# Row sums, identity and every fifth low part on GpSimd in a four-layer graph network on one core

## The chip, the cores and the metric

One core of one Trainium2 chip runs the whole program. The metric is the time of one execution on the device in microseconds (us), the median of 3 runs. An engine is called by its name in the profile: PE (matmuls), PEld (the same engine's weight loads), DVE (VectorE), ACT (ScalarE), POOL (GpSimd), SP (the queue that issues the big transfers).

## What is computed

Four layers of a graph network work on 4096 nodes with 128 features and one 4096x4096 matrix `adj`. Cut to what matters (`_layernorm` and a residual close every layer, weights and biases are small):

```python
def gnn0(x):                       # three rounds, the last one only up to v
    u = x
    for r in range(3):
        v = mlp(adj @ u, uv weights)
        u = mlp(adj @ v, vu weights)
    return v
x = layernorm(x + gnn0(x))
A = adj + eye; d = A.sum(axis=1) ** -0.5
x = layernorm(x + (d[:, None] * A * d[None, :] @ x) @ W1.T + b1)
x = layernorm(x + relu(d[:, None] * A * d[None, :] @ (x @ W2) + b2))
x = layernorm(x + (adj.T @ x) / adj.sum(axis=0)[:, None])
```

So `adj` (64 MB) is multiplied eight times: five times for the first layer, once for each of the other three. The row sums of `adj` are needed for `d`, the column sums for the last layer, and the identity is added to `adj` for the two convolutions.

## The kernel before, in words

`adj` is cut into 8x8 blocks of 512x512. A **load** brings one block (1 MB) from memory into one of the four slots of `raw` by one transfer on SP. Half a load, 128 partitions x 1024 columns, is a **granule** g. Each granule is split for a product of nearly full float32 accuracy in a one-pass format: ACT makes the high part, `mat_hi = raw` rounded (semaphore `hi_done`), DVE makes the low part, `mat_lo = raw - mat_hi` (line 469, semaphore `lo_done`). Both parts have five slots, so granule g uses slot g % 5 and can be split only when granule g-5 has been used for the last time (`FREED`). PE then does six matmuls of 512 columns for each **use** of a granule: for each of its two strips `mat_hi x u_hi`, `mat_lo x u_hi`, `mat_hi x u_lo` (lines 723 to 725), accumulated in `acc` or `part`.

There are eight **sweeps**, one for each product: 0 to 3 are `MLP_U`, 4 is `MLP_LAST`, 5 is `CONV_1`, 6 is `CONV_2`, 7 is `HYPER` (the transposed matrix). `visits` writes their order out by hand, and lets a block that is in the buffer serve the next sweep too where it can. So the stage of sweep 0 has 128 granules and 176 uses, each of the stages of sweeps 1 to 5 has 80 granules and 128 uses, that of sweep 6 has 80 granules and 80 uses, that of sweep 7 has 128 granules and 128 uses. Every engine's program is written out in that order: for each use t, DVE first does the steps of the **tails** that are due (`VECTOR_PLACES`: taking a finished output out of PSUM, the layer norm, the next operand), then the low parts of the granules that come free at t (`granules_at`).

`granule` of DVE has two more duties before the change:

- In sweeps 0 to 3 it adds the two 512-column strips of each of the 128 counted granules into `row_sums` (line 475, 256 instructions, a chain by the semaphore `row_added`). ACT gets the column sums as a by-product of its copy.
- For the eight diagonal blocks of sweep 5 and the eight of sweep 6 it adds the identity into the four diagonal squares of `raw` (line 483, 16 instructions of 4x128 columns, one load ahead). ACT may not make the high part before that (`diagonal_added`).

SP may overwrite a slot of `raw` when both low parts of the load that stood there are done and, if it was counted, its row sums too. POOL sets `row_sums` to zero at the start and issues the eight stores of the output in sweep 7, and does nothing else.

Of the kernel before, what the change touches and what calls it, by code (L numbers as in the profile page):

```python
# [7 lines left out]
P = 128  # L8
BLOCK = 512
BLOCKS = NODES // BLOCK  # L10
TILES = BLOCK // P
NODE_TILES = NODES // P
HALVES = 2
GRANULE_TILES = TILES // HALVES
GRANULE = GRANULE_TILES * BLOCK
RAW_SLOTS = 4
SPLIT_SLOTS = 5
ACC_BANKS = 4
PART_BANKS = 2

# [7 lines left out]
MLP_U, MLP_LAST, CONV_1, CONV_2, HYPER = range(5)  # L28
KINDS = [MLP_U, MLP_U, MLP_U, MLP_U, MLP_LAST, CONV_1, CONV_2, HYPER]
SWEEPS = len(KINDS)  # L30
FIRST_NORMED = BLOCKS * KINDS.index(MLP_LAST)
FIRST_HYPER = BLOCKS * KINDS.index(HYPER)
# [57 lines left out]
LOADS, ORDER = [], []  # L90
# [18 lines left out]
TAILS = [Tail(n, s, i, KINDS[s], done, (s, i, False) in SPAN) for n, (done, s, i) in enumerate(_ends)]  # L109
# [17 lines left out]
def is_counted(g):  # L127
    load, half = LOADS[g // HALVES], g % HALVES
    if load.phase >= COUNTING_SWEEPS:
        return False  # L130
    if load.i // 2 == load.j // 2:
        return load.phase == 2 * (load.j % 2) + half
    lower = load.i > load.j
    return load.phase == (0 if lower else 1) + 2 * ((load.i + load.j) % 2)
# [6 lines left out]
def adds_before(g):  # L141
    return GRANULE_TILES * sum(c < g for c in COUNTED)

def is_diagonal(load):
    return load.i == load.j and KINDS[load.phase] in (CONV_1, CONV_2)

DIAGONALS = [n for n, load in enumerate(LOADS) if is_diagonal(load)]

# [22 lines left out]
END = len(USES) + 12  # L174
# [6 lines left out]
def granules_at(t):  # L181

    return [g for g in range(GRANULES) if (FREED[g - SPLIT_SLOTS] if g >= SPLIT_SLOTS else -1) == t]

# [11 lines left out]
def gnn_stack(nc, stream, weights, mlp_biases, row_biases, constants, out):  # L196
    f32, f32r = mybir.dt.float32, mybir.dt.float32r
    ALU, ACT, AX = mybir.AluOpType, mybir.ActivationFunctionType, mybir.AxisListType

    ctx = ExitStack()  # L200
    with ctx:
# [6 lines left out]
        def sem(name):  # L208
            return ctx.enter_context(nc.semaphore(name))

        raw = sb("raw", [P, RAW_SLOTS, TILES * BLOCK])
# [55 lines left out]
        ones_set = sem("ones_set")  # L267
        hi_done = sem("hi_done")
        lo_done = sem("lo_done")
        use_done = sem("use_done")  # L270
        row_added = sem("row_added")
        diagonal_added = sem("diagonal_added")
# [26 lines left out]
        def cols(block):  # L299
            return slice(block * BLOCK, (block + 1) * BLOCK)  # L300
# [4 lines left out]
        def split_slot(g):  # L305
            return g % SPLIT_SLOTS

        def raw_of(g):
            start = (g % HALVES) * GRANULE
            return raw[:, g // HALVES % RAW_SLOTS, start:start + GRANULE]  # L310

        def over_tiles(row):
            return row.unsqueeze(1).to_broadcast([P, TILES, FEATURES])
# [4 lines left out]
        def wait_evacuated(engine, tail):  # L318
# [4 lines left out]
            else:  # L323
                engine.wait_ge(evacuated_by_act, evacuations(tail))

        CONSTANTS = 16 * (3 + 3)
        block = ctx.enter_context(nc.Block())

        @block.sync
        def _(sp):  # L330
            for n, load in enumerate(LOADS):
                if n < BLOCKS:

                    sp.dma_start(x_res[:, cols(n)],
                                 stream[X_T + n // TILES, :, cols(n % TILES)]).then_inc(x_loaded[n], 16)
                if n == X_RES_LOAD:
                    sp.wait_ge(x_natural, BLOCKS)
                    for k in range(X_T):
                        sp.dma_start(x_res[:, k * TILES * BLOCK:(k + 1) * TILES * BLOCK],
                                     stream[k, :, :]).then_inc(x_res_loaded, 16)  # L340
                if n >= RAW_SLOTS:
                    gone = HALVES * (n - RAW_SLOTS + 1)
                    sp.wait_ge(lo_done, gone)
                    if is_counted(gone - 1) or is_counted(gone - 2):
                        sp.wait_ge(row_added, adds_before(gone) + 1)
                where = (ADJ if KINDS[load.phase] == HYPER else ADJ_T) + load.i * BLOCKS + load.j
                sp.dma_start(raw[:, n % RAW_SLOTS, :], stream[where, :, :]).then_inc(raw_loaded[n % RAW_SLOTS], 16)

        @block.gpsimd
        def _(pool):  # L350
            nc.gpsimd.memset(ones[:], 1.0).then_inc(ones_set, 1)
            nc.gpsimd.memset(row_sums[:], 0.0).then_inc(row_added, 1)
            for tail in TAILS[FIRST_HYPER:]:
                pool.wait_ge(normed, tail.n - FIRST_NORMED + 1)
                pool.dma_start(out[tail.i, :, :], x_res[:, cols(tail.i)]).then_inc(out_stored, 16)
            pool.wait_ge(out_stored, 16 * BLOCKS)

        @block.scalar
# [98 lines left out]
        def _(dve):  # L457
# [7 lines left out]
                dve.wait_ge(vector_step, step_count[0])  # L465

            def granule(g):
                dve.wait_ge(hi_done, g + 1)
                nc.vector.tensor_tensor(mat_lo[:, split_slot(g), :], raw_of(g),  # L469
                                        mat_hi[:, split_slot(g), :].bitcast(f32), ALU.subtract).then_inc(lo_done, 1)  # L470
                if is_counted(g):
                    here = cols(LOADS[g // HALVES].i)
                    for t in range(GRANULE_TILES):
                        dve.wait_ge(row_added, adds_before(g) + t + 1)
                        nc.vector.tensor_tensor(row_sums[:, here], row_sums[:, here],  # L475
                                                raw_of(g)[:, t * BLOCK:(t + 1) * BLOCK],
                                                ALU.add).then_inc(row_added, 1)
                following = g // HALVES + 1
                if g % HALVES == 0 and following in DIAGONALS:
                    slot = following % RAW_SLOTS  # L480
                    dve.wait_ge(raw_loaded[slot], 16 * (following // RAW_SLOTS + 1))
                    squares = raw[:, slot, :].rearrange("p (s n) -> p s n", n=P)[:, 0:TILES * TILES:TILES + 1, :]
                    nc.vector.tensor_tensor(squares, squares, over_tiles(ident[:]),  # L483
                                            ALU.add).then_inc(diagonal_added, 1)

            def split_x(c):
                dve.wait_ge(x_hi_ready, c + 1)
# [138 lines left out]
        def _(pe):  # L626
# [70 lines left out]
            for t, use in enumerate(USES):  # L697
                if t % HALVES == 0 and HALVES <= t < HALVES * (BLOCKS - 1):
                    first_operand(t // HALVES + 1)
                own = use.sweep == PHASE_OF[t]  # L700
                if use.first and own:
                    n = TAIL[use.sweep, use.i].n
                    if n >= ACC_BANKS:
                        wait_evacuated(pe, TAILS[n - ACC_BANKS])
                elif use.first:
                    wait_part_free(PART[use.sweep, use.i].n)
                if use.sweep == 0:
                    pe.wait_ge(x_split, order_of(0).index(use.j) + 1)
                else:
                    pe.wait_ge(u_ready, TAIL[use.sweep - 1, use.j].n + 1)  # L710
                if FIRST_USE[use.granule] == t:
                    pe.wait_ge(lo_done, use.granule + 1)
                if own:
                    target = acc[TAIL[use.sweep, use.i].n % ACC_BANKS]
                else:
                    target = part[PART[use.sweep, use.i].n % PART_BANKS]
                high, low = u_hi[use.sweep % 2], u_lo[use.sweep % 2]
                for k in range(GRANULE_TILES):
                    jt = use.j * TILES + (use.granule % HALVES) * GRANULE_TILES + k
                    start, stop = use.first and k == 0, use.last and k == GRANULE_TILES - 1  # L720
                    strip = slice(k * BLOCK, (k + 1) * BLOCK)
                    hi, lo = mat_hi[:, split_slot(use.granule), strip], mat_lo[:, split_slot(use.granule), strip]
                    nc.tensor.matmul(target[:], high[:, tile(jt)], hi, start=start, stop=False)  # L723
                    nc.tensor.matmul(target[:], high[:, tile(jt)], lo, start=False, stop=False)  # L724
                    done = nc.tensor.matmul(target[:], low[:, tile(jt)], hi, start=False, stop=stop)  # L725
                done.then_inc(use_done, 1)
                for tail, step in steps_at(t, TENSOR_PLACES):
                    tail_step(tail, step)
                    if tail is DEGREE_TAIL:
                        third = {"dense2": 0, "dense3": 11, "natural": 22}[step]  # L730
                        sum_degrees(third, 10 if step == "natural" else 11)
# [36 lines left out]
```

## Time and profile before

| | us |
|---|---|
| median of 3 runs (1644.82 to 1645.56) | 1645.21 |
| the profiled execution's own time | 1641.68 |
| its span, from the first to the last instruction | 1639.6 |

| engine | busy us | share of the span |
|---|---|---|
| PE | 1563.4 | 95% |
| PEld | 1252.2 | 76% |
| DVE | 1260.7 | 77% |
| ACT | 935.7 | 57% |
| POOL | 8.2 | 1% |

The mean granted clock of PE is 0.989 of full speed. A busy share is an average over the eight sweeps, which have different limits; matmuls overlap, so a PE that is always "busy" still has a count of matmuls per microsecond that tells more. Windows of the trace are cut where a sweep's first matmul of lines 723 to 725 stands: each use is six of them, so the sweeps begin at 11.5, 280.8, 480.8, 685.5, 896.5, 1102.3, 1294.7 and 1435.3 us.

### The profile page before, as it was taken

Reading aid. Unit: us, or ns where it says so; the run is one execution under the profiler, and the core shown is the slowest. Engines: PE = TensorE matmul, PEld = TensorE weight load, DVE = VectorE, ACT = ScalarE, POOL = GpSimd, SP = SyncE. Lnnn points to the kernel's source line nnn. Section 1 sums busy time; section 2 is a strip of 40 time slices with the busy share of each in tenths; the row PEclk is TensorE's granted clock in tenths of the full one; section 3 lists DMA queues with packets and bytes.
Section 4 is the critical chain, followed back from the end, with each engine's and each line's share of the span. In section 5 each row is a group of like instructions: output and inputs, shape, how many; then the busy total and the mean of one; then the engine's idle time right before and its main releaser. Section 6 shows DMA issues by size and latency. Waiting matters only on the chain. (4 is left out here: it accounts for less than half of the span.)

```text
span 1639.6 us, 19326 instructions
## 1 busy us (share of the span) xinstructions
PE 1563.4 (95%) x6896; PEld 1252.2 (76%) x6896; DVE 1260.7 (77%) x1885; ACT 935.7 (57%) x1427; POOL 8.2 (1%) x14
## 2 busy tenths in 40 slices
PE   7999999999999999989999899998999988999997
PEld 6788888688876788768888678886888766777775
DVE  6887767777667677676774876669776699999997
ACT  5765655656555565555553555545455555676664
POOL 0000000000000000000000000000000000000000
PEclk9999999999999999999999999999999999999999
DMA  9976665756555555555654556656565677899995
GB/s 345 350 284 246 231 216 192 285 205 211 203 205 206 201 209 211 198 211 198 217 205 168 205 180 216 218 205 239 200 231 206 221 284 263 322 353 356 358 360 200
DMA packets 56172, 394.20 MB, mean 240 GB/s; under 512 B 6416, under 2 KB 7056, under 8 KB 8720
## 3 DMA queue, kind: packets, MB, share of 16 engines
q1 hardware_dynamic: 54432, 390.09, 65.6%
q0 software_dynamic: 640, 2.10, 0.3%
q8 instruction: 57, 0.93, 0.2%
q10 hardware_dynamic: 1008, 0.79, 0.1%
q14 instruction: 35, 0.29, 0.1%
HBM read 390.86 MB, written 2.10 MB: 240 GB/s over the span
## 5 line engine op out<-in xcount | busy, mean ns | idle before, releaser
L469 DVE TENSOR_TENSOR mat_lo<-raw,mat_hi 128x1024 fp32r<-128x1024 f32 x736 | 884.5, 1221 | 331.6 <-ACT mat_hi L368 241.6
L368 ACT ACTIVATE mat_hi<-raw 128x1024 fp32r<-128x1024 f32 x608 | 625.8, 1054 | 329.9 <-PE part L725 219.1
L723 PE MATMUL acc<-mat_hi,u_hi 128*128 128x512 f32 x1472 | 613.7, 417 | 32.6 <-DVE mat_lo L469 27.1
L725 PE MATMUL acc<-mat_hi,u_lo 128*128 128x512 f32 x1472 | 576.6, 392 | 0.0
L724 PE MATMUL acc<-mat_lo,u_hi 128*128 128x512 f32 x1472 | 576.3, 392 | 0.0
L723 PEld LDWEIGHTS acc<-mat_hi,u_hi 128*128 128x128 f32 x1472 | 278.5, 189 | 124.5 <-issue 66.9
L724 PEld LDWEIGHTS acc<-mat_lo,u_hi 128*128 128x128 f32 x1472 | 278.8, 189 | 67.5 <-issue 15.7
L725 PEld LDWEIGHTS acc<-mat_hi,u_lo 128*128 128x128 f32 x1472 | 277.9, 189 | 59.7
L723 PE MATMUL part<-mat_hi,u_hi 128*128 128x512 f32 x576 | 227.6, 395 | 7.0 <-DVE u_lo L572 7.0
L725 PE MATMUL part<-mat_hi,u_lo 128*128 128x512 f32 x576 | 225.9, 392 | 0.0
L724 PE MATMUL part<-mat_lo,u_hi 128*128 128x512 f32 x576 | 225.7, 392 | 0.0
L372 ACT ACTIVATE mat_hi<-raw 128x512 fp32r<-128x512 f32 x256 | 159.2, 623 | 101.0 <-PE part L725 86.6
L475 DVE TENSOR_TENSOR row_sums<-row_sums,raw 128x512 f32<-128x512 f32 x256 | 176.3, 689 | 4.4
L723 PEld LDWEIGHTS part<-mat_hi,u_hi 128*128 128x128 f32 x576 | 108.9, 189 | 31.3 <-issue 8.8
L724 PEld LDWEIGHTS part<-mat_lo,u_hi 128*128 128x128 f32 x576 | 108.9, 189 | 23.3 <-issue 1.0
L725 PEld LDWEIGHTS part<-mat_hi,u_lo 128*128 128x128 f32 x576 | 109.1, 189 | 22.8
L634 PE MATMUL tail<-act_t,w 128*128 128x512 f32 x144 | 78.0, 627 | 13.2 <-ACT act_t L412 13.1
L412 ACT ACTIVATE act_t<-out_t,b_mlp 128x512 f32<-128x512 f32 x24 | 17.3, 723 | 65.6 <-DVE out_t L501 65.6
L412 ACT ACTIVATE act_t<-tail,b_mlp 128x512 f32<-128x512 f32 x72 | 48.6, 676 | 2.8 <-PE tail L634 2.7
L372 ACT ACTIVATION_READ_ACCUMULATOR mat_hi<-raw 128x1 f32 x256 | 47.8, 187 | 0.0
L644 PEld LDWEIGHTS tail<-w,act_t 128*128 128x128 f32 x320 | 41.7, 191 | 6.4 <-ACT act_t L412 3.4
L634 PEld LDWEIGHTS tail<-act_t,w 128*128 128x128 f32 x144 | 27.1, 198 | 25.1 <-ACT act_t L412 18.2
(67 smaller groups left out, 475.4 us busy)
## 6 DMA issues: line engine op xcount, KB each, us to landing
raw<-stream SPq DMA_DIRECT2D x368, 1024.0 KB, 5.0
x_res<-stream SPq DMA_DIRECT2D x8, 256.0 KB, 9.6
x_res<-stream SPq DMA_DIRECT2D x2, 1024.0 KB, 9.9
out_blocks<-x_res POOLq DMA_DIRECT2D x8, 256.0 KB, 4.0
w<-weights ACTq DMA_DIRECT2D x1, 448.0 KB, 7.6
b_rows<-row_biases ACTq DMA_DIRECT2D x3, 64.0 KB, 7.3
w<-weights ACTq DMA_DIRECT2D x1, 64.0 KB, 5.4
ident<-constants ACTq DMA_DIRECT2D x1, 64.0 KB, 7.4
```

Source lines behind the costliest of these rows:

```text
L368: nc.scalar.activation(mat_hi[:, split_slot(g), :], raw_of(g), ACT.Copy).then_inc(hi_done, 1)
L372: done = nc.scalar.activation(mat_hi[:, split_slot(g), t * BLOCK:(t + 1) * BLOCK], raw_of(g)[:, t * BLOCK:(t + 1) * BLOCK], ACT.Copy, accu ...
L412: nc.scalar.activation(act_t[n % 2][:], source[:], ACT.Prelu, bias=b_mlp[:, bias:bias + 1], alpha=LEAK).then_inc(act_ready[k], 1)
L469: nc.vector.tensor_tensor(mat_lo[:, split_slot(g), :], raw_of(g), mat_hi[:, split_slot(g), :].bitcast(f32), ALU.subtract).then_inc(lo_done, 1)
L475: nc.vector.tensor_tensor(row_sums[:, here], row_sums[:, here], raw_of(g)[:, t * BLOCK:(t + 1) * BLOCK], ALU.add).then_inc(row_added, 1)
L634: nc.tensor.matmul(where[:], w[:, (tail.sweep % 2) * 3 + k, :], act_t[n % 2][:], start=True, stop=True).then_inc(dense_done[k - 1], 1)
L644: done = nc.tensor.matmul(where[:, tile(c)], act_t[n % 2][:, tile(c)], w[:, layer, :], start=True, stop=True)
L723: nc.tensor.matmul(target[:], high[:, tile(jt)], hi, start=start, stop=False)
L724: nc.tensor.matmul(target[:], high[:, tile(jt)], lo, start=False, stop=False)
L725: done = nc.tensor.matmul(target[:], low[:, tile(jt)], hi, start=False, stop=stop)
```

## The change

POOL gets a program in the same order t as the other engines. It makes the row sums in sweeps 0 to 3, it adds the identity at the granule itself (before: one load ahead, on DVE), and from sweep 5 on it makes the low part of each granule with g % 5 == 4: 16 of 80 in the stage of sweep 5, 16 of 80 in that of sweep 6, 26 of 128 in that of sweep 7. These signal `pool_lo_done`; PE and SP wait for the semaphore of whichever engine made the low part (`wait_low`). The stores of the output stand in POOL's program where their normalise step is due.

```diff
+def low_on_pool(g):
+    return LOADS[g // HALVES].phase >= KINDS.index(CONV_1) and g % POOL_SHARE == POOL_SHARE - 1
+def lows_before(g):
+    return sum(low_on_pool(q) == low_on_pool(g) for q in range(g))
...
+        def wait_low(engine, g):
+            engine.wait_ge(pool_lo_done if low_on_pool(g) else lo_done, lows_before(g) + 1)
...
-                    sp.wait_ge(lo_done, gone)
+                    wait_low(sp, gone - 2)
+                    wait_low(sp, gone - 1)
...
+            def granule(g):                                   # POOL
+                load = g // HALVES
+                if g % HALVES == 0 and load in DIAGONALS or is_counted(g):
+                    pool.wait_ge(raw_loaded[load % RAW_SLOTS], 16 * (load // RAW_SLOTS + 1))
+                if g % HALVES == 0 and load in DIAGONALS:
...
+                    nc.gpsimd.tensor_tensor(diagonal_squares(load), diagonal_squares(load), over_tiles(ident[:]),
+                                            ALU.add).then_inc(diagonal_added, 1)
+                if is_counted(g):
+                    here = cols(LOADS[load].i)
+                    for t in range(GRANULE_TILES):
+                        pool.wait_ge(row_added, adds_before(g) + t + 1)
+                        nc.gpsimd.tensor_tensor(row_sums[:, here], row_sums[:, here],
+                                                raw_of(g)[:, t * BLOCK:(t + 1) * BLOCK],
+                                                ALU.add).then_inc(row_added, 1)
+                if low_on_pool(g):
+                    pool.wait_ge(hi_done, g + 1)
+                    nc.gpsimd.tensor_tensor(mat_lo[:, split_slot(g), :], raw_of(g),
+                                            mat_hi[:, split_slot(g), :].bitcast(f32),
+                                            ALU.subtract).then_inc(pool_lo_done, 1)
+            for t in range(-1, END):
+                for g in granules_at(t):
+                    granule(g)
+                for tail in TAILS[FIRST_HYPER:]:
+                    if tail.done + VECTOR_PLACES[HYPER]["normalise"] == t:
+                        pool.wait_ge(normed, tail.n - FIRST_NORMED + 1)
+                        pool.dma_start(out[tail.i, :, :], x_res[:, cols(tail.i)]).then_inc(out_stored, 16)
...
             def granule(g):                                   # DVE
+                if low_on_pool(g):
+                    return
                 dve.wait_ge(hi_done, g + 1)
...
-                if is_counted(g):
-                    ...                                       # the two adds into row_sums
-                if g % HALVES == 0 and following in DIAGONALS:
-                    ...                                       # the add of the identity
...
-                    pe.wait_ge(lo_done, use.granule + 1)
+                    wait_low(pe, use.granule)
```

This is the whole of POOL's queue before:

```order
L761 ISA
L761 MEMSET const-float32-0.0 128x1
L761 MEMSET const-float32-1.0 128x1
L761 MEMSET const-bfloat16-1.0 128x1
L761 MEMSET const-uint8-127 128x1
L349 UNCONDITIONAL_BRANCH
L351 MEMSET ones 128x1
L352 MEMSET row_sums 128x4096
L355 DMA out_blocks<-x_res 128x512 x8
```

And this is POOL's queue in the changed kernel from the row sums into sweep 5 (its line 387 is the row sum, 381 the identity, 392 the low part):

```order
L387 TENSOR_TENSOR row_sums<-row_sums,raw 128x512 x256
L381 TENSOR_TENSOR raw<-raw,ident 128x4x128
L392 TENSOR_TENSOR mat_lo<-raw,mat_hi 128x1024
L381 TENSOR_TENSOR raw<-raw,ident 128x4x128
L392 TENSOR_TENSOR mat_lo<-raw,mat_hi 128x1024
L381 TENSOR_TENSOR raw<-raw,ident 128x4x128
L392 TENSOR_TENSOR mat_lo<-raw,mat_hi 128x1024
L381 TENSOR_TENSOR raw<-raw,ident 128x4x128 x2
L392 TENSOR_TENSOR mat_lo<-raw,mat_hi 128x1024 x5
```

POOL's queue has gained 256 row sums, 16 identities and 58 low parts.

The second place is in DVE's queue in the middle of the stage of sweep 6. Before, from the statistics of one tail to the normalising of its output (469 is the low part, 483 the identity):

```order
L536 BN_STATS stats<-sum_n 128x6 x4
L538 MEMSET wait_carrier 128x1
L540 BN_AGGR moments<-stats 128x2 x4
L542 TENSOR_SCALAR var_eps<-moments 128x4
L469 TENSOR_TENSOR mat_lo<-raw,mat_hi 128x1024
L483 TENSOR_TENSOR raw<-raw,ident 128x4x128
L469 TENSOR_TENSOR mat_lo<-raw,mat_hi 128x1024
L546 RECIPROCAL inv_root<-root 128x4
L548 SCALAR_TENSOR_TENSOR newton<-var_eps,inv_root 128x4
L551 SCALAR_TENSOR_TENSOR better_root<-root,newton 128x4
L554 RECIPROCAL rstd<-better_root 128x4
```

The same place in the changed kernel, where line 518 is DVE's low part:

```order
L571 BN_STATS stats<-sum_n 128x6 x4
L573 MEMSET wait_carrier 128x1
L575 BN_AGGR moments<-stats 128x2 x4
L577 TENSOR_SCALAR var_eps<-moments 128x4
L518 TENSOR_TENSOR mat_lo<-raw,mat_hi 128x1024
L581 RECIPROCAL inv_root<-root 128x4
L583 SCALAR_TENSOR_TENSOR newton<-var_eps,inv_root 128x4
L586 SCALAR_TENSOR_TENSOR better_root<-root,newton 128x4
L589 RECIPROCAL rstd<-better_root 128x4
```

One low part and the identity have left this stretch of DVE's queue for POOL's; the rest stands in the same order.

## Rows read from the trace of the kernel before

**Rows 1.** Windows by sweep: the window, its length, each engine's busy us, clock, DMA.

```profile
core 0: us, PE busy (x) PEld busy (x) DVE busy (x) ACT busy (x) POOL busy (x), PEclk, DMA share, GB/s
0.00:280.00 280.00, 270.94 (x1205) 220.13 (x1206) 207.02 (x212) 172.06 (x277) 3.75 (x6) 1.00 0.73 266
280.00:480.00 200.00, 196.31 (x866) 157.19 (x865) 144.65 (x157) 114.07 (x210) 0.00 (x0) 1.00 0.62 222
...
1102.00:1295.00 193.00, 185.60 (x839) 152.46 (x838) 146.73 (x312) 96.37 (x129) 0.00 (x0) 0.99 0.61 218
1295.00:1435.00 140.00, 122.33 (x535) 93.39 (x534) 137.97 (x283) 84.03 (x99) 0.00 (x0) 1.00 0.79 287
1435.00:1628.00 193.00, 183.65 (x801) 145.00 (x800) 179.08 (x305) 131.48 (x143) 3.93 (x7) 1.00 0.91 343
```

**Rows 2.** Waits in sweeps 1 to 4 (280 to 1102 us): total, times, longest.

```profile
DVE mat_lo L469 <- ACT mat_hi L368: 157.4, 115, 5.6
ACT mat_hi L368 <- PE part L725: 141.5, 96, 3.6
```

**Rows 3.** Waits in the stage of sweep 6 (1295 to 1435 us).

```profile
PEld acc L723 <- issue: 25.1, 28, 2.0
...
PE acc L723 <- DVE mat_lo L469: 13.6, 15, 1.6
```

**Rows 4.** DVE's groups, stage of sweep 6: count, busy us, mean ns, idle before.

```profile
L469 DVE TENSOR_TENSOR mat_lo<-raw,mat_hi 128x1024 fp32r<-128x1024 f32 x79 | 93.5, 1216 | 0.1
...
L531 DVE SCALAR_TENSOR_TENSOR sum_n<-sum_n,x_res 128x512 f32<-128x512 f32 x7 | 4.8, 692 | 0.2
L567 DVE TENSOR_TENSOR u_lo<-x_res,u_hi 128x512 fp32r<-128x512 f32 x7 | 4.8, 684 | 0.0
...
L483 DVE TENSOR_TENSOR raw<-raw,ident 128x512 f32<-128x512 f32 x6 | 4.1, 685 | 0.0
```

**Rows 5.** Timeline of DVE in sweep 6: start, us, instruction.

```profile
1320.57 1.22 DVE L469 TENSOR_TENSOR mat_lo<-raw,mat_hi 128x1024 fp32r<-128x1024 f32 x1
1321.70 0.87 DVE L536 BATCH_NORM_STATS2 stats<-sum_n 128x6 f32<-128x128 f32 x4
```

**Rows 6.** Windows as in group 1: early in sweep 0, and six rows of sweep 7.

```profile
60.00:120.00 60.00, 60.00 (x266) 48.54 (x265) 49.63 (x49) 44.40 (x66) 0.00 (x0) 1.00 0.86 316
1476.35:1621.49 145.14, 138.00 (x601) 109.05 (x601) 135.03 (x229) 99.90 (x108) 3.39 (x6) 1.00 0.94 354
```

**Rows 7.** Timeline of POOL in sweep 7: the first and seventh store.

```profile
1476.35 0.68 POOL L355 DMA_DIRECT2D out_blocks<-x_res  x1 [1472.07 <-DVE x_res L558]
...
1621.49 0.54 POOL L355 DMA_DIRECT2D out_blocks<-x_res  x1 [23.78 <-DVE x_res L558]
```

**Rows 8.** Waits in six rows of sweep 7 (1476.35 to 1621.49 us).

```profile
ACT mat_hi L368 <- DMA raw<-stream: 33.6, 32, 2.9
...
DVE mat_lo L469 <- ACT mat_hi L368: 7.9, 11, 1.3
PE acc L723 <- DVE mat_lo L469: 7.1, 12, 0.8
```

**Rows 9.** Timeline of POOL at the start: its only long instruction.

```profile
0.77 3.51 POOL L352 MEMSET row_sums<- 128x4096 f32 x1
```

**Rows 10.** The costliest groups, whole span, shapes apart: DVE's two-operand forms.

```profile
L469 DVE TENSOR_TENSOR mat_lo<-raw,mat_hi 128x1024 fp32r<-128x1024 f32 x736 | 884.5, 1221 | 331.6 <-ACT mat_hi L368 241.6 <-ACT mat_hi L372 84.7
...
L475 DVE TENSOR_TENSOR row_sums<-row_sums,raw 128x512 f32<-128x512 f32 x256 | 176.3, 689 | 4.4
...
L501 DVE TENSOR_TENSOR out_t<-acc,partial 128x512 f32<-128x512 f32 x36 | 24.7, 687 | 4.4 <-PE acc L725 4.3
```

More of the change, by code:

```diff
@@ L17 @@
 SPLIT_SLOTS = 5
+POOL_SHARE = 5
 ACC_BANKS = 4
@@ L269, in gnn_stack @@
         lo_done = sem("lo_done")
+        pool_lo_done = sem("pool_lo_done")
         use_done = sem("use_done")
@@ L324, in wait_evacuated, with diagonal_squares @@
                 engine.wait_ge(evacuated_by_act, evacuations(tail))
+        def wait_low(engine, g):
+            engine.wait_ge(pool_lo_done if low_on_pool(g) else lo_done, lows_before(g) + 1)
+        def diagonal_squares(load):
+            squares = raw[:, load % RAW_SLOTS, :].rearrange("p (s n) -> p s n", n=P)
+            return squares[:, 0:TILES * TILES:TILES + 1, :]
         CONSTANTS = 16 * (3 + 3)
@@ L352, in _ @@
             nc.gpsimd.memset(row_sums[:], 0.0).then_inc(row_added, 1)
-            for tail in TAILS[FIRST_HYPER:]:
-                pool.wait_ge(normed, tail.n - FIRST_NORMED + 1)
-                pool.dma_start(out[tail.i, :, :], x_res[:, cols(tail.i)]).then_inc(out_stored, 16)
+            def granule(g):
[3 more added lines that the diff above has]
+                if g % HALVES == 0 and load in DIAGONALS:
+                    if load == DIAGONALS[0]:
+                        pool.wait_ge(constants_loaded, CONSTANTS)
+                    nc.gpsimd.tensor_tensor(diagonal_squares(load), diagonal_squares(load), over_tiles(ident[:]),
[19 more added lines that the diff above has]
+                        pool.dma_start(out[tail.i, :, :], x_res[:, cols(tail.i)]).then_inc(out_stored, 16)
             pool.wait_ge(out_stored, 16 * BLOCKS)
@@ L470, in granule @@
                                         mat_hi[:, split_slot(g), :].bitcast(f32), ALU.subtract).then_inc(lo_done, 1)
-                if is_counted(g):
[L472 to L478, printed above, removed]
-                if g % HALVES == 0 and following in DIAGONALS:
[L480 to L484, printed above, removed]
             def split_x(c):
```

## The prediction

> **What bounds the kernel now.** I read the windows by sweep first, because one busy share for the whole span hides that the sweeps have different limits. In the stage of sweep 1, PE is busy 196.31 of 200 us and DVE 144.65; sweeps 2 to 4 look the same [rows 1]. The waits say who paces whom there: ACT waits for PE to give back a split slot (141.5 us), and DVE waits for ACT (157.4 us) [rows 2]. So PE is the limit in sweeps 0 to 4, and nothing that DVE does there is late. In sweep 5, PE is busy 185.60 of 193 and DVE 146.73: still PE's [rows 1].
>
> In sweep 6 it turns. DVE is busy 137.97 of 140 us, PE 122.33 with only 535 matmuls [rows 1]. PE waits 13.6 us for DVE's low part, its weight load another 25.1 us with no releaser shown, and DVE's low parts have 0.1 us of idle time before 79 of them [rows 3, 4]. Each granule is used once here, so a low part is needed for every six matmuls, and the tails stand in the same queue. DVE is the bound.
>
> In sweep 7, the stores of two neighbouring output rows are (1621.49 - 1476.35) / 6 = 24.19 us apart [rows 7]. Over those six rows the DMA share is 0.94 at 354 GB/s, ACT waits 33.6 us for transfers, DVE is busy 135.03 of 145.14, and PE waits for DVE 7.1 us [rows 6, 8]. Memory is the bound, and DVE has 10.1 us to spare in 145, or 7%: next to the bound, not far below it.
>
> **What the change takes from DVE.** A low part's record is 1.22 us, but the next instruction starts 1321.70 - 1320.57 = 1.13 us after it, so 1.13 is what it costs DVE [rows 5]. Stage by stage:
> - Sweeps 0 to 3: 256 row sums of 0.689 us [rows 10], at most 176 us. They lie in stages where DVE is not the limit, so this is worth nothing by itself; the cover is the roughly 55 us in 200 in which DVE waits for ACT [rows 1, 2].
> - Sweep 5: 16 x 1.13 = 18 us and eight identities; also under PE, worth 0 to 2 us.
> - Sweep 6: 16 x 1.13 = 18.1, and eight identities of 0.6 (a record of 0.685 [rows 4] less the same overlap of 0.09) = 4.8, together 22.9 us. DVE's own work falls from 138.0 to 115.1 us.
> - Sweep 7: 26 x 1.13 = 29 us, behind the transfers; in the six rows measured, 19.2 x 1.13 = 21.7, so 135.0 becomes 113.3.
>
> **What it puts on POOL.** No row shows a two-operand instruction on POOL. The nearest is its memset of 4096 columns in 3.51 us, 0.857 ns a column [rows 9]. One pass at that rate over 1024 columns is 0.88 us, the lower end. Three passes, two operands read and one result written one after the other, are 2.63 us, the upper end. DVE's two sizes give 1221 - 689 = 532 ns for 512 columns, and a fixed part of 157 ns [rows 10]. I take two passes (two reads, the write beside them) and that fixed part: 2 x 0.88 + 0.16 = 1.9 us for a low part, and 1.0 us for a row sum or an identity; nearer to the upper end, because two operands must come in. The GPSIMD Engine Reference of the Trainium skill, "Elementwise — side-by-side cycle accounting", measures 4497 ns for an add of 2048 float32 columns on GpSimd, 1.96 times VectorE; an estimate from it is 2.25 us for 1024, and the sum below would come out some 6 us higher. No run here shows it.
>
> POOL's load by my value: sweep 6 has 16 x 1.9 + 8 x 1.0 = 38.4 us in 140, six rows of sweep 7 have 19.2 x 1.9 = 36.5 us in 145, sweeps 1 to 3 each 64 x 1.0 = 64 in 200. It is far from full, even at the upper end. What is late next if POOL is slow is the slot of `raw` (SP waits for both low parts and the row sums) and PE's own wait for granule g % 5 == 4; a low part of 1.9 in place of 1.2 us is later by 0.7 us, which is less than a use of six matmuls. On POOL itself, a store of sweep 7 queues between low parts and costs 0.54 us of issue [rows 7]. The moved identity starts only when POOL has passed the low part ahead of it; ACT then waits up to 1.9 + 1.0 us for it, 16 times, with up to five split slots of work already made ahead. I put that at nothing in sweep 5, and into the uncertainty of sweep 6.
>
> **What POOL takes from DVE.** This is the term that decides. POOL's new instructions read two operands from SBUF, as DVE's low part does, and it works at the same time. Call s the share of POOL's time that DVE loses. Its ends are 0 (side by side, no hindrance) and 1 (every us of POOL stops DVE). The trace has no POOL work beside DVE, only that DVE takes 689 ns for two operands from SBUF and 687 ns with one from PSUM [rows 10], which shows no slow second operand for DVE alone. If an instruction of POOL and one of DVE with two SBUF operands cannot run together, then s is DVE's share of such work: low parts 93.5, line 531 4.8, line 567 4.8, identities 4.1 [rows 4], 107.2 of 138.0 us or 0.78. I take s = 0.8. Break-even in sweep 6 is 115.1 + 38.4 s = 138.0, so s = 0.6.
>
> SBUF — State Buffer of the Trainium skill, "Who interferes with whom", states that a VectorE instruction with two SBUF inputs and a GpSimd instruction that reads SBUF share a read interface, and that the one which comes second waits until the first has ended. By that rule s is near my 0.8; without it s is 0. No row of the kernel before can show it, as POOL reads nothing there.
>
> **The sum**, with s = 0.8:
> - Sweeps 0 to 4: DVE in a 200 us stage goes from 144.65 to about 144.65 - 64 x 0.6 + 0.8 x 64 = 157 us. It still waits; 0 us.
> - Sweep 5: 146.7 - 22.9 + 0.8 x 38.4 = 154.5 us of 193; mostly hidden. But PE waited for DVE's tails there and those get later by up to one POOL instruction: +1 us.
> - Sweep 6: 115.1 + 0.8 x 38.4 = 145.8 us against 138.0, and DVE sets the end: +8 us.
> - Sweep 7: 113.3 + 0.8 x 36.5 = 142.5 of 145.14 us; the transfers still bound it, but DVE's spare time falls from 10.1 to 2.6 us and slots of `raw` come free later: +2 us.
> Together +11 us on the profiled execution's 1641.7, so 1652.7. The median of the runs lies 3.5 us above that execution: **1656 us**.
>
> **The rivals.**
> - *DVE and POOL don't hinder each other (s = 0).* DVE in sweep 6 falls to 115 us and PE becomes the limit: its 535 matmuls at 60 / 266 = 0.2256 us [rows 6] take 120.7 us, and the 40 MB of its loads at 354 GB/s 118.5 us. The stage takes about 121 instead of 140: -19 us. Sweep 7 stays with memory, -2; sweep 5 gains -2, the tails of sweeps 0 to 4 -1. Together -24: 1621 us. For it speaks that sweep 6 is so clearly DVE's; against it, that it needs s well below 0.6 at once with a short POOL instruction. It decides for faster wherever s times POOL's price in sweep 6 is below 22.9 us.
> - *Full exclusion with the dear POOL instruction (s = 1, 2.63 us).* Sweep 6: 115.1 + 16 x 2.63 + 8 x 1.4 = 168 us, +30. Sweep 7: 113.3 + 19.2 x 2.63 = 163.8 against 145.1 in six rows of eight, +25 in all; sweep 5 +4. 1704 us.
> - *A wash.* With s near 0.6, or a POOL instruction of 1.4 us at s = 0.8, sweep 6 stays at 140 us and nothing else moves: 1645 us.
>
> **How the numbers follow.** The forecast, some exclusion, has 0.44 with its own range of 1649 to 1672 (a price of 1.6 to 2.25 us and s from 0.7 to 0.9). No hindrance has 0.33, 1615 to 1641. The dear case has 0.10, above 1672. The wash has 0.13. The ends of s are likelier than its middle, as such a conflict is there or isn't; that I give it more than half is a choice, for DVE's time in sweep 6 is 78% of the exposed kind. A measurement of this kernel tells about 0.2% (3.3 us) from no change. Slower: 0.44 less a little at its near edge, plus 0.10, gives 0.52; faster 0.35; same 0.13. To leave out 2 in 10, the range takes in the forecast, nearly all of the no-hindrance case and part of the dear one: 1618 to 1680.
>
> **What the profile after would show.** In sweep 6, DVE's low parts on 128x1024: a mean of 1.22 us means s = 0; one clearly above it, or gaps before them that end with a POOL instruction, means exclusion. POOL's low part has its own row: 1.9 expected. PE's matmuls in sweep 6 span 148 us by my sum, 121 by the rival. In sweeps 0 to 4 the windows keep their lengths within 1 us. Six rows of sweep 7 take 145 to 147 us. The prediction is wrong if DVE runs untouched beside POOL, if POOL's price is off by more than half, or if row sums on POOL hold slots of `raw` in sweeps 0 to 3 and PE runs dry where I put 0.

## The result and the profile after

The changed kernel takes 1674.88 us (median of 4 runs, 1673.35 to 1679.61) against 1645.38 us before (4 runs): **ratio 1.019, 95% interval 1.017 to 1.021**, 29.5 us slower. The direction was forecast, the size was not: +11 us forecast, and 1674.88 us lies above the 1649 to 1672 us of the forecast itself, though inside the whole range, which took in the dear case too. The profiled execution has a span of 1673.1 us where it was 1639.6, +33.5.

The windows by sweep answer to [rows 1], cut at the same places of the program:

```profile
core 0: us, PE busy (x) PEld busy (x) DVE busy (x) ACT busy (x) POOL busy (x), PEclk, DMA share, GB/s
282.00:481.00 199.00, 195.70 (x864) 156.84 (x863) 133.43 (x94) 113.38 (x208) 117.92 (x64) 1.00 0.62 221
...
1097.00:1295.00 198.00, 188.45 (x831) 154.22 (x831) 136.52 (x284) 96.33 (x127) 58.19 (x24) 0.97 0.60 211
1295.00:1452.00 157.00, 130.48 (x539) 97.60 (x537) 151.94 (x265) 87.56 (x103) 58.99 (x23) 0.96 0.75 264
1452.00:1661.00 209.00, 185.28 (x796) 146.17 (x797) 182.75 (x279) 130.16 (x140) 85.29 (x32) 0.98 0.86 313
```

From the first matmul of a sweep to that of the next, to a tenth: sweeps 0 to 4 together 1090.8 before, 1084.5 after (-6.3); sweep 5 192.4 and 198.6 (+6.2); sweep 6 140.7 and 156.7 (+16.0); sweep 7 192.7 and 209.4 (+16.7). In sweep 7, the DMA share fell from 0.91 to 0.86 while DVE is busy only 182.75 of 209 us: neither memory nor DVE is full there any more.

POOL's own instructions, and DVE's low part, in the costliest groups (busy us, mean ns of one, then idle before and its releasers):

```profile
L518 DVE TENSOR_TENSOR mat_lo<-raw,mat_hi 128x1024 fp32r<-128x1024 f32 x678 | 993.4, 1489 | 387.1 <-ACT mat_hi L415 281.2
...
L387 POOL TENSOR_TENSOR row_sums<-row_sums,raw 128x512 f32<-128x512 f32 x256 | 471.0, 1840 | 388.4 <-DMA raw<-stream 368.8
...
L392 POOL TENSOR_TENSOR mat_lo<-raw,mat_hi 128x1024 fp32r<-128x1024 f32 x58 | 175.0, 3018 | 345.0 <-ACT mat_hi L415 345.0
...
L381 POOL TENSOR_TENSOR raw<-raw,ident 128x512 f32<-128x512 f32 x16 | 30.2, 1893 | 214.9 <-DMA raw<-stream 214.9
```

DVE's low part, 1221 ns in [rows 10], is 1489 on average. Duration by line (min/median/max) tells a price from a wait:

```profile
L387 POOL TENSOR_TENSOR row_sums<-row_sums,raw x256: 1266/2092/2368, 8.4 to 862.4; 128x512 f32<-128x512 f32 x128
...
L392 POOL TENSOR_TENSOR mat_lo<-raw,mat_hi x58: 2371/2586/8130, 1092.4 to 1655.2; 128x1024 fp32r<-128x1024 f32 x58
...
L381 POOL TENSOR_TENSOR raw<-raw,ident x16: 1281/2196/2292, 1075.2 to 1419.3; 128x512 f32<-128x512 f32 x16
...
L518 DVE TENSOR_TENSOR mat_lo<-raw,mat_hi x678: 1193/1225/3431, 10.0 to 1656.4; 128x1024 fp32r<-128x1024 f32 x170
```

DVE's median is 1225 ns (1221 before); single instructions became up to 2.2 us longer, nearly a whole instruction of POOL. Undisturbed, POOL takes 1.27 us for 512 columns and 2.37 to 2.40 for 1024. How the two meet stands in the timelines of sweep 7 (start, us, instruction; DVE, POOL and PE apart):

```profile
1546.16 6.89 DVE L518 TENSOR_TENSOR mat_lo<-raw,mat_hi 128x1024 fp32r<-128x1024 f32 x6
...
1574.83 10.18 DVE L518 TENSOR_TENSOR mat_lo<-raw,mat_hi 128x1024 fp32r<-128x1024 f32 x5
```

```profile
1546.54 0.56 POOL L402 DMA_DIRECT2D out_blocks<-x_res  x1 [6.74 <-DVE x_res L593]
1547.12 8.13 POOL L392 TENSOR_TENSOR mat_lo<-raw,mat_hi 128x1024 fp32r<-128x1024 f32 x1
...
1575.22 0.56 POOL L402 DMA_DIRECT2D out_blocks<-x_res  x1 [5.42 <-DVE x_res L593]
1575.80 2.52 POOL L392 TENSOR_TENSOR mat_lo<-raw,mat_hi 128x1024 fp32r<-128x1024 f32 x1
1581.46 2.47 POOL L392 TENSOR_TENSOR mat_lo<-raw,mat_hi 128x1024 fp32r<-128x1024 f32 x1 [3.15 <-ACT mat_hi L415]
```

```profile
1555.39 0.77 PE L758 MATMUL acc<-mat_hi,u_hi 128*128 128x512 f32 x1 [4.90 <-POOL mat_lo L392]
```

Two outcomes of one meeting. At 1574.83 five low parts on DVE take 10.18 us, where a run of five took 5.7: POOL's two subtractions (2.52 + 2.47) came in between and DVE stood still. At 1546.16 six low parts run through in 6.89 us, as fast as ever, and POOL's subtraction, begun 1 us into the run, ends only at 1555.25, 2.2 us after the run. It was behind DVE for the whole run, and PE, which takes the granules in order, stood still for 4.90 us. The waits in the whole of sweep 7, before (1435 to 1628 us) and after (1452 to 1661 us):

```profile
ACT mat_hi L368 <- DMA raw<-stream: 40.7, 38, 2.9
...
PE acc L723 <- DVE mat_lo L469: 9.2, 16, 0.8
...
ACT mat_hi L368 <- PE acc L725: 1.9, 5, 0.8
```

```profile
ACT mat_hi L415 <- DMA raw<-stream: 35.1, 34, 2.5
...
POOL out_blocks L402 <- DVE x_res L593: 27.4, 7, 6.7
...
ACT mat_hi L415 <- PE acc L760: 17.6, 22, 6.7
PE acc L758 <- DVE mat_lo L518: 14.4, 15, 2.0
...
PE acc L758 <- POOL mat_lo L392: 10.3, 6, 4.9
```

### The profile page after: what moved, and what is told of

Same layout as the page of the kernel before. It is cut to its first block, busy times and chain, and to the rows that moved or that the text cites. A ratio compares the mean times of both kernels' runs of the same rounds, so it can differ in the third digit from the quotient of the medians.

```text
span 1673.1 us, 19741 instructions
## 1 busy us (share of the span) xinstructions
PE 1572.9 (94%) x6896; PEld 1258.8 (75%) x6896; DVE 1232.5 (74%) x1555; ACT 939.0 (56%) x1427; POOL 684.2 (41%) x344
## 4 chain that ended last, share of the span: by engine, by line
PE 70%; DVE 18%; ACT 4%; issue 3%; DMA 3%; POOL 2%; ACTq 0%; DVEq 0%; SPq 0%
PE acc L758 14%; PE acc L759 13%; PE acc L760 13%; DVE mat_lo L518 10%; PE part L758 8%; PE part L760 8%; PE part L759 8%; PE tail L669 4%; ACT mat_hi L415 3%; DMA raw<-stream 3%; PE tail L679 2%; POOL mat_lo L392 2%; DVE x_res L593 1%; DVE sum_n L560 1%; DVE stats L571 1%
## 5 line engine op out<-in xcount | busy, mean ns | idle before, releaser
L518 DVE TENSOR_TENSOR mat_lo<-raw,mat_hi 128x1024 fp32r<-128x1024 f32 x678 | 993.4, 1489 | 387.1 <-ACT mat_hi L415 281.2
L387 POOL TENSOR_TENSOR row_sums<-row_sums,raw 128x512 f32<-128x512 f32 x256 | 471.0, 1840 | 388.4 <-DMA raw<-stream 368.8
L392 POOL TENSOR_TENSOR mat_lo<-raw,mat_hi 128x1024 fp32r<-128x1024 f32 x58 | 175.0, 3018 | 345.0 <-ACT mat_hi L415 345.0
L381 POOL TENSOR_TENSOR raw<-raw,ident 128x512 f32<-128x512 f32 x16 | 30.2, 1893 | 214.9 <-DMA raw<-stream 214.9
L459 ACT ACTIVATE act_t<-out_t,b_mlp 128x512 f32<-128x512 f32 x24 | 17.3, 723 | 60.2 <-DVE out_t L536 60.2
L459 ACT ACTIVATE act_t<-tail,b_mlp 128x512 f32<-128x512 f32 x72 | 48.5, 675 | 2.6 <-PE tail L669 2.5
```

The costliest lines, as they stand in the source:

```text
L381: nc.gpsimd.tensor_tensor(diagonal_squares(load), diagonal_squares(load), over_tiles(ident[:]), ALU.add).then_inc(diagonal_added, 1)
L387: nc.gpsimd.tensor_tensor(row_sums[:, here], row_sums[:, here], raw_of(g)[:, t * BLOCK:(t + 1) * BLOCK], ALU.add).then_inc(row_added, 1)
L392: nc.gpsimd.tensor_tensor(mat_lo[:, split_slot(g), :], raw_of(g), mat_hi[:, split_slot(g), :].bitcast(f32), ALU.subtract).then_inc(pool_lo ...
L459: nc.scalar.activation(act_t[n % 2][:], source[:], ACT.Prelu, bias=b_mlp[:, bias:bias + 1], alpha=LEAK).then_inc(act_ready[k], 1)
```

## Experiments

Theory A: an instruction of POOL that reads SBUF and one of DVE that reads two operands from it exclude each other, and that costs time where DVE sets the pace. Theory C came with the trace above: where DVE has time to spare, the cost is that a part comes late, on either engine. The rivals: POOL's work as such, the wait for the moved identity, and one loss that sweeps 6 and 7 share.

**The parts of the change, one at a time.** First the row sums alone: `low_on_pool` returns False, and the identity goes back to DVE.

```diff
 def low_on_pool(g):
-    return LOADS[g // HALVES].phase >= KINDS.index(CONV_1) and g % POOL_SHARE == POOL_SHARE - 1
+    return False
```

> Of the change only the row sums stand on POOL; all low parts and the identities stay on DVE. Theory A (POOL and DVE exclude each other, and it costs only where DVE sets the pace, sweep 6, or where PE waits for a part made on POOL): DVE's low parts in sweeps 0 to 3 still grow to a mean near 1.57 us, and the time is 0 to 6 us below the kernel before (1639 to 1645 us), since the changed kernel reached sweep 5 5.6 us earlier. Theory B (any POOL work beside DVE costs PE time through late low parts or held raw slots, in every sweep): 5 us or more above it.

Measured: 1640.26 us, ratio 0.9972 (0.9961 to 0.9982): 3.5 us faster. DVE's low parts in sweeps 0 to 3 have means of 1.54 to 1.60 us. DVE's groups in sweeps 1 to 4 of this kernel:

```profile
L512 DVE TENSOR_TENSOR mat_lo<-raw,mat_hi 128x1024 fp32r<-128x1024 f32 x321 | 468.4, 1473 | 262.1 <-ACT mat_hi L410 177.5 <-ACT mat_hi L414 83.1
```

There, exclusion is plain and free: DVE still stands idle for 262 us, nearly all of it until ACT has made a high part, and ACT waits for PE. Theory A stands, B falls.

Second, the low parts alone (row sums and identities on DVE as before).

> Of the change only every fifth low part from sweep 5 on stands on POOL; row sums and identities stay on DVE. Theory A: nearly the whole loss is here, 25 to 35 us above the kernel before (1670 to 1680 us), and DVE's low parts in sweep 6 have a mean near 1.55 us. Theory B, or a loss that comes mostly from the identity (ACT waited 18.5 us for it in the changed kernel): under 20 us above.

Measured: 1675.03 us, ratio 1.019 (1.017 to 1.021), +31.3 us; DVE's low part in sweep 6 has a mean of 1.49 us, a little less than the 1.55 expected (in the changed kernel, with POOL's identities too, it is 1.59). The loss is here.

Third, the identities alone.

> Of the change only the 16 identities stand on POOL, at their own load in place of one load ahead. Theory A: a POOL identity of 1.28 us takes the port for longer than the 0.6 us that DVE saves, but not by much: 0 to 4 us above the kernel before. The rival, that ACT's wait for the late identity is a large part of the loss: 8 us or more above.

Measured: 1645.25 us, ratio 1.001 (1.0001 to 1.0019), +1.5 us, though ACT waits 9.8 us for POOL's identity in sweeps 5 and 6. The identity alone is small. Beside the low parts it may be more: sweep 5 is 2.5 us longer with the low parts alone, 0.3 with the identities alone, 6.2 with both. This is one profile of each, and the clock differs between them as well (see the point on the granted clock below).

Fourth and fifth, the low parts in one sweep only (below for sweep 6; for sweep 7 the line has `>= KINDS.index(HYPER)`):

```diff
-    return LOADS[g // HALVES].phase >= KINDS.index(CONV_1) and g % POOL_SHARE == POOL_SHARE - 1
+    return LOADS[g // HALVES].phase == KINDS.index(CONV_2) and g % POOL_SHARE == POOL_SHARE - 1
```

> Every fifth low part on POOL in sweep 6 alone (16 of them). There DVE sets the pace. By busy time with the measured price: DVE 138 - 18 + 0.8 x 16 x 2.39 = 151 us, 12 us above the kernel before. If the lateness of single low parts adds to it as in sweep 7: 16 us or more. If sweeps 6 and 7 share one loss because a slow sweep 6 also starts sweep 7 late in its transfers, the sum of this and of the kernel with sweep 7 alone (+14 us) exceeds the +31 us of both together.

> Every fifth low part on POOL in sweep 7 alone (26 of them), all else as before. Sweep 7 was bound by the transfers, and DVE had 7% to spare. Theory A in the form of my prediction (only DVE's busy time counts): 0 to 3 us above the kernel before. Theory C (the order of the port counts: POOL's low part comes up to 8 us late behind a run of DVE's, and PE, which takes granules in order, waits for it): 12 to 20 us above, with PE waiting for POOL's low part about 10 us and again as much for DVE's.

Measured: sweep 6 alone 1658.06 us, ratio 1.0091 (1.0075 to 1.0107), +14.4 us; sweep 7 alone 1657.81 us, ratio 1.008 (1.0063 to 1.0097), +14.1 us. Together 28.5 of the 31.3 us, which leaves about what sweep 5 grew: the losses add. For sweep 6, +14.4 lies between the 12 of busy time alone and the 16 of added lateness. The sweep grew by 13.5 us (154.2 for 140.7): DVE's busy time by 9.9, its idle time by 3.6. So busy time is most of it, and its 12 was reached with a share of 0.8, where DVE's instructions became 24.7 us longer, two thirds of the 38.2 us that 16 subtractions take undisturbed. For sweep 7, busy time said at most 3 us (6.5 with POOL's measured price) and lateness 12 to 20, with waits of PE for POOL of about 10 us: 14.1 and 11.2 were measured, so busy time falls and lateness fits. The trace has both signs of it, POOL's range of durations and PE's waits:

```profile
L378 POOL TENSOR_TENSOR mat_lo<-raw,mat_hi x26: 2380/2514/7613, 1432.4 to 1639.4; 128x1024 fp32r<-128x1024 f32 x26
...
  PE acc L756: 11.2, 7
```

**The disputed cost by itself.** Three kernels keep all the work of the kernel before where it was and give POOL 58 extra instructions, at the places of the low parts that the change moves. Nobody waits for them; only the stores of the output stand behind them in POOL's queue.

```diff
+                    if LOADS[g // HALVES].phase >= KINDS.index(CONV_1) and g % 5 == 4:
+                        pool.wait_ge(hi_done, g + 1)
+                        pool.wait_ge(extra_done, extra)
+                        nc.gpsimd.tensor_tensor(row_sums[:, 0:1024], row_sums[:, 1024:2048], row_sums[:, 2048:3072],
+                                                ALU.subtract).then_inc(extra_done, 1)
+                        extra += 1
```

The other two have `nc.gpsimd.tensor_copy(row_sums[:, 0:2048], row_sums[:, 2048:4096])` and `nc.gpsimd.memset(row_sums[:, 0:2784], 0.0)` in its place.

> The kernel before with 58 additional POOL subtractions of 128x1024 columns, two operands read from and one written to the row sums' tile after its last use, each at the place of a low part that the change moves; nobody waits for them, DVE keeps all its work, so the result is unchanged. Theory A (exclusion between instructions that each read two operands from SBUF): DVE's low parts become longer by whole multiples up to 2.4 us, and the time is 40 to 80 us above the kernel before: sweep 6 +28, six rows of sweep 7 from 135 to 172 us of DVE. The rival (the loss came from waits for POOL's results, not from the port): no change within 3 us.

> As the kernel with 58 additional subtractions, but each is a copy of 2048 columns: one operand read. If any read of POOL excludes a two-operand instruction of DVE: DVE's low parts grow by up to the copy's own time (about 1.8 us if a column costs what the memset's does), 20 to 60 us above the kernel before. If only POOL's second operand collides: as before within 3 us.

> As the kernel with 58 additional subtractions, but each is a memset of 2784 columns, near 2.4 us on POOL, which reads nothing. If what is shared is the way by which SBUF is read: DVE's rows stay at 1.22 us, time as before within 3 us. If POOL's work as such, or its writes, disturbs DVE: as with the subtractions, 40 us or more above.

Measured: two operands 1723.83 us, ratio 1.0485 (1.0468 to 1.0503), +80 us; one operand 1697.32 us, 1.033 (1.0314 to 1.0345), +53.5 us; write only 1644.76 us, 1.0003 (0.9992 to 1.0015). POOL's instruction in the three traces:

```profile
L361 POOL TENSOR_TENSOR row_sums<-row_sums x58: 2372/3250/9338, 1099.5 to 1705.0; 128x1024 f32<-128x1024 f32 x58
```

```profile
L361 POOL COPY row_sums<-row_sums x58: 1894/2768/12281, 1098.8 to 1676.9; 128x2048 f32<-128x2048 f32 x58
```

```profile
L361 POOL MEMSET row_sums<- x58: 2421/2429/2458, 1098.3 to 1623.5; 128x2784 f32 x58
```

The memset never waits, and disturbs no low part in sweep 6: over that window of its own trace, the busy times of DVE, PE and PEld are those of [rows 1] to a hundredth:

```profile
1295.00:1435.00 140.00, 122.32 (x534) 93.38 (x534) 137.97 (x284) 84.94 (x100) 37.86 (x16) 1.00 0.80 290
```

The same 2.4 us with two operands read make DVE's low part wait, here in sweep 6 of that kernel, POOL first and DVE under it:

```profile
1344.45 2.88 POOL L361 TENSOR_TENSOR row_sums<-row_sums 128x1024 f32<-128x1024 f32 x1 [7.60 <-ACT mat_hi L380]
```

```profile
1344.44 0.69 DVE L543 SCALAR_TENSOR_TENSOR sum_n<-sum_n,x_res 128x512 f32<-128x512 f32 x1
1345.05 3.36 DVE L481 TENSOR_TENSOR mat_lo<-raw,mat_hi 128x1024 fp32r<-128x1024 f32 x1
```

POOL waits 0.5 us for DVE's 0.69, then DVE's 1.22 become 3.36. So it is POOL's reading that excludes DVE's low part, with one operand as with two, and neither POOL's writes nor the lateness of its results is needed for it. In sweep 6 this is the whole loss of that kernel: DVE's instructions became 33 us longer, and the sweep took 174.5 us in place of 140.7. The prediction took this rule from SBUF — State Buffer of the Trainium skill, "Who interferes with whom". The traces agree that one of the two waits, with 2.1 us added to a 1.22 us instruction and nothing under a memset of the same length; how long it waits is another matter, as POOL waited for up to six instructions of DVE in the timeline above, and not only for the first.

**Where sweep 7's loss comes from.** The low parts stay on POOL in sweep 7 alone. In the first variant the stores of the output go out from ACT's queue.

```diff
-                        pool.wait_ge(normed, tail.n - FIRST_NORMED + 1)
-                        pool.dma_start(out[tail.i, :, :], x_res[:, cols(tail.i)]).then_inc(out_stored, 16)
...
+                    if tail.done + VECTOR_PLACES[HYPER]["normalise"] + 1 == t:
+                        act.wait_ge(normed, tail.n - FIRST_NORMED + 1)
+                        act.dma_start(out[tail.i, :, :], x_res[:, cols(tail.i)]).then_inc(out_stored, 16)
```

> As the kernel with POOL's low parts in sweep 7 alone, but the eight stores of the output are issued by ACT, so that none stands in POOL's queue ahead of a low part. If the store (POOL waits there for the normalised row) is what makes POOL's low part meet the run of five or six low parts on DVE: 3 to 8 us below that kernel (1650 to 1655 us). If POOL would meet that run in any case: no change within 3 us.

Measured: 1652.87 us, ratio 1.0057 (1.0042 to 1.0071), +9.2 in place of +14.1. In its trace

```profile
L378 POOL TENSOR_TENSOR mat_lo<-raw,mat_hi x26: 2360/2848/3311, 1435.7 to 1637.0; 128x1024 fp32r<-128x1024 f32 x26
...
  PE acc L756: 2.9, 5
```

no low part of POOL takes over 3.31 us, and PE's waits for them fall from 11.2 to 2.9 us. The store made POOL wait for the normalised row, and with that come to its low part just as DVE, back from the tail, began a run of five or six. Taking it away gives back 4.9 us, a third of the loss. That is a net figure: ACT now waits for the normalised row in its turn, 7.9 us ahead of its high parts.

In the second, DVE stands aside: it waits for `pool_lo_done` at each granule that is POOL's.

```diff
             def granule(g):                                   # DVE
+                if low_on_pool(g):
+                    dve.wait_ge(pool_lo_done, lows_before(g) + 1)
```

> As the kernel with POOL's low parts in sweep 7 alone, but DVE waits at each of these granules until POOL has finished its low part. POOL's low part is then never held up by a run of DVE's: its longest is under 3.7 us (7.6 before), and PE's wait for it is a few us in place of 11. Theory C (late low parts): at least as fast as the kernel without the wait, 1650 to 1658 us. Busy time alone: DVE has 18.7 + 3.2 x 2.6 = 27 us of work and standing still in a row that took 24.2, so 22 us slower than the kernel before, 1665 us or more.

Measured: 1659.38 us, ratio 1.0101 (1.0084 to 1.0118), +15.8: between what the two theories said, and undecided for both. POOL's longest is 5.44 us, not under 3.7: a run of three low parts of DVE still went ahead of it. PE waits only 1.8 us for POOL, but DVE stands 41 us for it. Lateness was exchanged for standing still.

In the third, with the stores on ACT, `POOL_SHARE = 10` leaves 13 low parts on POOL.

> As the kernel with POOL's low parts in sweep 7 alone and the stores on ACT (+9 us), but only every tenth granule, 13 low parts in place of 26. If DVE's busy time decides: six rows hold 135 - 9.6 x 1.13 + 0.8 x 9.6 x 2.39 = 142.5 us of DVE in 145.1, under the transfers' time, so within 1 us of the kernel before. If each low part on POOL costs its own delay whatever DVE has to spare: half of +9, so 3 to 6 us above.

Measured: 1647.95 us, ratio 1.003 (1.002 to 1.0041), +4.3, about half of +9.2. No threshold shows at DVE's spare time; with the stores on ACT, each low part on POOL in sweep 7 costs some 0.35 us. A part of both figures can be the stores on ACT themselves, as the kernel before with its stores there was not run; ACT's wait for the normalised rows is 7.9 us with 26 low parts and 11.2 with 13.

**A version to beat both.** Row sums on POOL, and in sweep 6 ACT applies the layer norm, DVE making `shift = -mean * rstd`.

```diff
+                elif step == "normalise":                     # ACT, CONV_2
+                    act.wait_ge(shift_ready, n - FIRST_HYPER + BLOCKS + 1)
+                    for c in range(TILES):
+                        done = nc.scalar.activation(x_res[:, tile(tail.i * TILES + c)], sum_n[n % 2][:, tile(c)],
+                                                    ACT.Identity, bias=shift[n % 2][:, c:c + 1],
+                                                    scale=rstd[n % 2][:, c:c + 1])
+                    done.then_inc(normed, 1)
```

> A version made to beat both: the row sums on POOL alone (as measured, -0.28%), and in sweep 6, where DVE is the bound, ACT applies the layer norm's scale and shift in place of DVE (eight tails of four instructions), DVE making only the 4-column shift. DVE loses 8 x (1.02 - 0.1) = 7 us of work in sweep 6: 1632 to 1636 us, 0.6 to 0.8% below the kernel before. If the bound in sweep 6 is the order of the tails and not DVE's work: as the kernel with the row sums alone.

Measured: 1649.6 us, ratio 1.004 (1.0024 to 1.0056), 6 us above the kernel before, where the expectation had 1632 to 1636 us or the 1640 of the row sums alone. Sweep 6 grew from 140.7 to 151.5 us though DVE has less to do; its waits say how:

```profile
ACT x_res L464 <- DVE shift L602: 23.4, 7, 6.1
PE acc L771 <- DVE mat_lo L521: 18.7, 12, 2.7
DVE mat_lo L521 <- ACT mat_hi L412: 16.9, 7, 2.7
```

ACT waits in its queue for the shift and then works 32 instructions of 0.48 us, with the next high parts behind them; DVE's low parts, which never waited in sweep 6 [rows 4], now wait 16.9 us for ACT. The best kernel of this study is the one with the row sums alone on POOL, 0.28% below the kernel before and about 35 us below the changed one.

## Why the prediction missed the size

- **What bounds each sweep** was right: the row sums moved out of PE's sweeps cost nothing there, and most of the loss is in sweeps 6 and 7. In the sum for sweep 6 there is a small misreading: of its eight identities only six stand inside the stage ([rows 4] has x6).
- **The share s.** The mechanism was right: exclusion by reads, shown by the extra instructions. The lengthening of DVE's instructions in sweep 6 over their undisturbed times adds up to about 34 us. POOL's 16 low parts and six identities there take 45.9 us undisturbed, so the share is 0.74, near the 0.8 taken. The rival without hindrance falls, and so does the wash. The dear case was near in POOL's price (2.63 us, measured 2.39) and the measured time lies above 1672 us as it said, but its s = 1 gave +30 and +25 us for sweeps 6 and 7, which grew by 16.0 and 16.7.
- **POOL's price** was too low: "1.9 us for a low part, and 1.0 us for a row sum or an identity", from two passes at the memset's rate. Measured undisturbed: 2.39 and 1.28. With it the sum for sweep 6 is 115.1 + 0.8 x (16 x 2.39 + 8 x 1.28) = 153.9 us against 138.0, +15.9, and the sweep grew by 16.0. That the two meet so closely is luck: with the 34 us that the trace shows in place of 0.8 x 48.5 it is 149.1 us, +11, and 3 us more of the growth is idle time of DVE (5 us of 157 against 2 of 140). Still, the price is the mis-sized term of sweep 6, worth 8 us at the share that the prediction took; some 2 us stay unexplained. The estimate of 2.25 us from the GPSIMD Engine Reference of the Trainium skill, "Elementwise — side-by-side cycle accounting", was the nearer one, and it too lies under what the trace shows.
- **Sweep 7, "+2 us"** is the step that failed. I compared DVE's busy time with the transfers' and took what was under it as hidden. Even the right price gives only 113.3 + 0.8 x 19.2 x 2.39 = 150 us in six rows of 145, so some +6 for the sweep; it was +16.7, with DVE idle for 26 us of 209. The sweep has four slots of `raw` and five of the split parts, and a granule is used 1.5 us after the one before it. POOL's subtraction is 2.4 us when it runs at once and up to 8.1 when DVE holds a run, and a late part stops PE (10.3 us, and 14.4 us for DVE's low parts, 9.2 before), then ACT for want of a slot (17.6 us, 1.9 before), then the transfers (DMA share 0.86, 0.91 before). I did name "PE's own wait for granule g % 5 == 4", but priced it at 0.7 us of delay without the wait for DVE, and called the stores' place in POOL's queue 0.54 us of issue. The wait of the store, 27.4 us in all, is what brought POOL's low parts into DVE's runs; with the stores elsewhere a third of the loss went. The rest grows with the number of low parts on POOL; how much of it is POOL's own lateness and how much that of DVE's held low parts was not separated.
- **Sweep 5, "+1"**, was +6.2; 2.5 of it are the low parts. **Sweeps 0 to 4, 0**: they gained, -6.3 in the profiles and -3.5 by the timed kernel with the row sums alone. Sweeps 2, 3 and 4 each became 1.5 to 2.6 us shorter, where the prediction allowed 1. Part of it can be the clock (next point). The rest is open: PE is the limit there, and DVE's evacuations may simply come a little sooner (ACT waits 60.2 us for them in sweeps 0 to 4, 65.6 before), which was not tested.
- **The granted clock**, which the prediction left out, is 0.96 in sweep 6 after and 1.00 before. It was at its lower level (1.2 of 2.4 GHz) three times for 3.4 to 6.8 us, after PE had stood still for some 2 us. Where PE is the limit this can be priced: sweep 1 took 199.7 to 200.0 us in the runs in which the clock did not fall there, and up to 201.7 in those in which it fell once for 3.4 us. In sweeps 0 to 4 it was low for 27.3 us before, 17.1 after and 20.5 with the row sums alone; an estimate from sweep 1's figure gives up to 5 of the 6.3 us gained, and 3 of the 4.8 which the profile with the row sums alone shows. In sweep 5 it was low for 3.4 us before, 6.8 with the low parts alone and 13.7 after; the same estimate gives up to 5 of its +6.2 us, so what looks there like a cost of low parts and identities together may be the clock. No run here separates them.
- The sum of the parts is right within noise: -3.5, +1.5 and +31.3 make +29.3, measured +29.5.

## What to carry to other kernels

Work that reads SBUF did not run beside VectorE's two-operand work when it was moved to GpSimd: of GpSimd's time, about twice VectorE's for the same work, VectorE lost some 0.7. The move paid only where VectorE had slack and nobody waited for the part, as with the row sums here, and then 0.28%. Where a buffer is four or five slots deep, add to the busy time of either engine the delay of each moved part, with the wait for a whole run of the other engine and for whatever stands ahead of it in its own queue. In sweep 7 that came to 0.35 to 0.54 us for each of the 26 parts (9.2 and 14.1 us in all), with VectorE's busy time well under the sweep's.

## What the runs showed of the hardware that I had not expected

```profile
1494.51 1.10 DVE L553 TENSOR_SCALAR var_eps<-moments 128x4 f32<-128x4 f32 x1
```

```profile
1493.17 2.42 POOL L361 MEMSET row_sums<- 128x2784 f32 x1 [3.49 <-ACT mat_hi L379]
```
